# A two-batch transformer layer on one core: planned order and 128-row score tiles, against a fixed job table, 64-row score tiles and sums on GpSimd

### Which function is being tuned?

```python
# 16 heads of 8 channels; B, T = 2, 256; context of 512 keys x 64 channels
x = layernorm(x + attn(x))     # A: self-attention, all heads share one key and one value of 8 channels
x = layernorm(x + xattn(x, ctx))  # B: causal self-attention of 256 keys, plus C: attention over the 512 context keys
x = layernorm(x + ffn(x))      # 8 experts, top 2

def attn: softmax(q k^T) v, then Wo                    # q scaled by 8 ** -0.5
def xattn: (softmax(causal(q k^T) * s) v + softmax(qc kc^T * s) vc) @ Wp
def ffn:
    comb = top-2 softmax gate, 8 weights for each token, 6 of them zero
    for e in range(8):
        a, b = split(x @ W1[e].T + b1[e])              # 2 x 256 columns
        out += ((a * sigmoid(b)) @ Wo.T + bo) * comb[e]
```

### What does the change do?

The list from `plan()` goes; each engine gets a fixed sequence of jobs, with the PSUM tile named in it (three `w`, two `t`, one `y`, no `m`).

- A score matmul reads 48 rows (51 with the shift) of one head at partition 0 or 64, in place of 128 rows. The query tiles have no zero halves any more.
- In B and C the unit of the second scores is 128 queries of a pair of heads with all keys, in place of 256 queries; a matmul has 128 columns in place of 512 or 256. The same holds for `PV` of B and C.
- The context keys are stacked by 12 DMAs from the split parts, without selecting matmuls and ScalarE copies.
- Experts are done in pairs: one 1024-column tile, one tanh and one product for two. 12 of the 16 weighted sums, 9 of the 16 splits of maxima, three of the splits of projections, and all normalisations are on GpSimd.
- After the second attention the chain of projection, norm and gate runs for 128 tokens at a time, and so does the end.

```diff
-def plan():
...
+ORDER = {
+    "pe": """
+        JQA0:w0 JKA0:w1 VA:w2 JKA1:w0 RQA00:t0 RKA0:w1 JQA1:w0 SA011:w1 SA010:w2 RQA01:t0 SA031:w2 SA020:w1 RKA1:w0 RQA10:t1
...
+    "sp": """
+        w0 w1 w2 w3 w4 w5 w6 w7 K00 K10 K02 K12 mA00 bb mA01 K01 K11 K03 K13 K05 K15 K04 K14 mA10 mA11 mC000 mC001 mB00 mC010
...
-                        last = nc.tensor.matmul(o[:], q_pairs_a[:, 4 * g + h, q0 + qt * P:q0 + (qt + 1) * P],
-                                                k_stack_a[:, b, :, :].rearrange("p i k -> p (i k)"), start=True, stop=True)
...
-                        last = nc.tensor.matmul(o[:], q[:, qt * P:(qt + 1) * P],
-                                                k_stack_c[:, pair, b * TC:(b + 1) * TC], start=True, stop=True)
...
+                elif kind == "SA":
+                    _, b, p, i = job
...
+                    o = take(slot, job)
+                    for a in range(QT):
+                        last = nc.tensor.matmul(o[:, a * T:(a + 1) * T], q_stack["A"][half(i), p, q0 + a * P:q0 + (a + 1) * P],
+                                                k_stack_a[half(i), b, :], start=True, stop=True)
...
+                elif kind == "SC":
+                    _, b, q, p, i = job
...
+                    give(nc.tensor.matmul(o[:], q_stack["C"][half(i), p, q0 + q * P:q0 + (q + 1) * P],
+                                          k_stack_c[half(i), p, b * TC:(b + 1) * TC], start=True, stop=True), job)
...
-                        for n in range(2):
-                            k0 = b * TC + (2 * (j // 2) + n) * P
-                            last = nc.tensor.matmul(o[:, n * 512:(n + 1) * 512], k_stack_c[:, pair, k0:k0 + P],
-                                                    q_heads[part][:, b, pair, :, :].rearrange("p i q -> p (i q)"),
-                                                    start=True, stop=True)
...
+                elif kind == "UC":
+                    _, b, q, p = job
...
+                    for kt in range(4):
+                        for i in range(2):
+                            c0 = i * 512 + kt * P
+                            last = nc.tensor.matmul(o[:, c0:c0 + P], k_stack_c[half(i, KROW), p, b * TC + kt * P:b * TC + (kt + 1) * P],
+                                                    q_stack["C"][half(i, KROW), p, q0 + q * P:q0 + (q + 1) * P],
                                                     start=True, stop=True)
...
+                elif kind == "PC":
...
+                    for kt in range(4):
+                        for j in range(4):
...
+                            last = nc.tensor.matmul(y_open[32 * j:32 * j + VW, c * P:(c + 1) * P],
+                                                    v_c[:, 4 * b + kt, VD * head:VD * head + VW], probs[:, u, c0:c0 + P],
+                                                    start=(kt == 0), stop=(kt == 3), tile_position=(0, 32 * j))
...
+                elif kind == "K":
+                    _, i, t = job
...
+                    row = HALF * i + D * t
+                    sp.dma_start(k_stack_c[row:row + D, :, :], part_c[half(i, HALF), TERM_PART_K[t], :]).then_inc(s_kc, 16)
...
+                elif kind == "aP":
+                    _, b, q, e = job
...
+                    for m in range(2):
+                        to = dst if e + m == 0 else weighted[:, m, :]
+                        ins = G.tensor_scalar(to, src[:, m, :], gate["comb"][:, 2 * b + q, e + m:e + m + 1], None, ALU.mult)
+                    link(ins)
+                    if e:
+                        link(G.tensor_tensor(dst, dst, weighted[:, 0, :], ALU.add))
+                    G.tensor_tensor(dst, dst, weighted[:, 1, :], ALU.add).then_inc(s_gated["pool"], 1)
+                    pool.wait_ge(s_gated["pool"], nth[job])
```

More of the change, by code:

```diff
@@ L66 @@
-COSTS = {"SA": (0.23, 0.66), "SB": (0.28, 0.55), "SC": (0.34, 0.66), "MS": (0.0, 0.92), "MT": (0.16, 0.32),
[6 rows of a table removed]
[L73 to L81, removed]
-def plan():
[L95 to L209, removed]
-            rank = t - urgency(q[at[n]], t)
-            if best is None or rank < best[0] - 0.01:
-                best = (rank, t, n)
-        _, t, n = best
-        s = streams[n][at[n]]
-        at[n] += 1
-        if s[0] in "SU":
-            ahead[0] += heads[s[0] + s[1]] * (1 if s[0] == "S" else -1)
-        key = {"S": "S", "U": "U", "PV": "P"}.get(s[0])
-        pe, rest = COSTS[key + s[1] if key else "RS " + s[1] if s[0] == "RS" else s[0]]
-        if pe:
-            free_at["pe"] = t + pe
-        eng = EVICT[s[1]] if s[0] == "RS" else reader.get(s[0], "dve")
-        end = t + pe
-        if s[0] != "PV" or s in closes:
-            end = max(end, free_at[eng]) + rest
-            free_at[eng] = end
-        r = "y" if s in closes else "wt"[s[2] % 2] if s[0] == "F" else "w" if s[:2] == ("RS", "kA") else region.get(s[0])
-        if r:
-            used[r] = used[r][1:] + [end]
-        done[s] = last_of[n] = end
-        out.append(s)
@@ L241, in build @@
[L241 to L247 removed]
+    order = {e: jobs(text) for e, text in ORDER.items()}
+    nth, engine_of = {}, {}
@@ new lines, in build @@
+    for e, listed in order.items():
+        seen = {}
+        for job, _ in listed:
+            seen[job[0]] = seen.get(job[0], 0) + 1
+            nth[job] = seen[job[0]]
+            engine_of[job] = e
+    groups = [("A", b, g) for b in range(B) for g in range(2)] + [("B", b, q) for b in range(B) for q in range(QT)]
+    groups += [("C", b, q, g) for b in range(B) for q in range(QT) for g in range(2)]
+    mb_of = {g: n for n, g in enumerate(groups)}
+    nth_on = {e: {job: n for n, (job, _) in enumerate(listed)} for e, listed in order.items()}
@@ new lines, in build @@
+    tanhs = [job for job, _ in order["act"] if job[0] == "th"]
+    products = [job for job, _ in order["dve"] if job[0] == "f"]
+    seconds, last_part = [], {}
+    for job, _ in order["dve"]:
+        if job[0] in ("nB", "nC"):
+            if job[1:] in last_part:
+                seconds.append(job[1:])
+            last_part[job[1:]] = job[0][1]
+    split_no = {}
+    for e in ("dve", "pool"):
+        listed = [job for job, _ in order[e] if job[0] in ("sA", "sB", "sC")]
+        split_no.update({job: n + 1 for n, job in enumerate(listed)})
@@ new lines, in build @@
+    nth_second = {chunk: n + 1 for n, chunk in enumerate(seconds)}
+    nth_var = {}
+    for p, kind in (("A", "zA"), ("X", "zX"), ("O", "oX")):
+        tiles = [2 * job[1] + (job[2] if len(job) > 2 else 0) for job, _ in order["dve"] if job[0] == kind]
+        nth_var.update({(p, t): n + 1 for n, t in enumerate(tiles)})
+    units = [job for job, _ in order["act"] if job[0] in ("EA", "EB", "EC")]
+    unit_of = {job: n for n, job in enumerate(units)}
+    values = [job for job, _ in order["pe"] if job[0] in ("PA", "PB", "PC")]
@@ new lines, in build, with maxima_of, split_job, value_job @@
+    value_no = {job: n + 1 for n, job in enumerate(values)}
+    def maxima_of(g):
+        if g[0] == "A":
+            return [("MA", g[1], 4 * g[2] + n, i) for n in range(4) for i in range(2)]
+        if g[0] == "B":
+            return [("MB", g[1], g[2], n, i) for n in range(4 if g[2] else 2) for i in range(2)]
+        return [("MC", g[1], g[2], 4 * g[3] + n, i) for n in range(4) for i in range(2)]
+    def split_job(g):
+        return ("s" + g[0],) + g[1:]
+    def value_job(unit):
+        kind, b = unit[:2]
+        if kind == "EA":
+            return ("PA", b, unit[2] // 4, 1)
+        if kind == "EB":
+            return ("PB",) + unit[1:]
+        return ("PC", b, unit[2], unit[3] // 2)
@@ new lines, in build @@
+        xpb = dict.fromkeys("AXO", sb("xpb", [P, NT, C]))
+        z = dict.fromkeys("AXO", sb("z", [P, NT, C]))
+        stats = {p: sb(f"stats_{p}", [P, NT, 6]) for p in "AXO"}
+        mv = {p: sb(f"mv_{p}", [P, NT, 2]) for p in "AXO"}
+        rstd = {p: sb(f"rstd_{p}", [P, NT, 1]) for p in "AXO"}
+        fin = x_sb
+        gT = sb("gT", [P, NT, HF])
+        b1_sb = gT[0:E, 0:2, :].rearrange("e t n -> e (t n)")
+        b1_room = sb("b1_room", [P, 3, 2 * HF], BF16)
+        b1_part = b1_room[0:E]
@@ new lines, in build @@
+        warm, zero = sb("warm", [P, 1]), sb("zero", [P, 1])
+        gate = {k: sb(f"gate_{k}", [P, NT, n]) for k, n in (
+            ("nmax", 1), ("sum", 1), ("rsum", 1), ("exp", 8), ("score", 8), ("top", 8), ("tsum", 1), ("rtop", 1),
+            ("index", 8), ("half", 2), ("both", 1), ("one0", 8), ("one1", 8), ("comb", 8))}
+        gate_i = sb("gate_i", [P, NT, 8], U32)
+        tanh_b = part_c[:].rearrange("p r n -> p (r n)").bitcast(F32).rearrange("p (r n h) -> p r n h", r=NTANH, n=2)
+        gated = [val_c[:, 2 * n * HF:2 * (n + 1) * HF].rearrange("p (n h) -> p n h", n=2) for n in range(2)] + [first[0][:, 0:2 * HF].rearrange("p (n h) -> p n h", n=2)]
@@ L381, in wait_emptied, with last_max, gated_kind, wait_gated @@
             eng.wait_ge(free[r], k + 1)
-        def y_slot(part, b, g):
```

(186 more changed lines are left out.)

1289 lines of the change are left out of this document (677 added, 612 removed), and 6 rows, old and new, of the table COSTS.

### Where does the old version spend its time?

The page is one execution under the profiler, slowest core; times in us unless marked ns, Lnnn a source line. Parts: engine busy times, 40 slices in busy tenths (PEclk is TensorE's granted clock), DMA queues, the critical chain, the costliest instruction groups (busy, mean ns, idle before and its releaser), DMA issues.

```text
span 238.3 us, 3881 instructions
## 1 busy us (share of the span) xinstructions
PE 202.9 (85%) x1366; PEld 93.8 (39%) x1366; DVE 168.1 (71%) x455; ACT 118.7 (50%) x162; POOL 38.6 (16%) x111
## 2 busy tenths in 40 slices
PE   3998789866787896899898899999999999889942
PEld 3741143344544231254454232454354443334321
DVE  7826986844768239389796998986742588997762
ACT  3473065556870572655868882647865423233210
POOL 5596992002000000002000000010000020001111
PEclk9999999999859889999999999999999999999995
DMA  5500000000000202003000200000000000000000
GB/s 143 181 3 0 2 3 2 2 3 6 0 1 19 74 0 91 3 1 92 0 3 2 88 3 2 0 6 1 3 2 4 0 0 0 1 3 11 11 0 22
DMA packets 2826, 4.70 MB, mean 20 GB/s; under 512 B 376, under 2 KB 1328, under 8 KB 2808
## 3 DMA queue, kind: packets, MB, share of 16 engines
q1 hardware_dynamic: 2808, 4.46, 6.5%
HBM read 4.02 MB, written 0.26 MB: 18 GB/s over the span
## 4 chain that ended last, share of the span: by engine, by line
PE 56%; DVE 27%; ACT 6%; issue 5%; DMA 3%; POOL 1%; SPq 1%; POOLq 0%; DVEq 0%; ACTq 0%
DVE mneg L797 15%; PE y L610 12%; PE t L443 6%; PE t L576 4%; PE t L683 4%; PE w L489 3%; PE w L683 3%; DVE gated L928 2%; PE w L477 2%; PE t L625 2%; PE w L484 2%; PE t L565 2%; PE t L502 2%; PE t L558 1%; PE m L697 1%
## 5 line engine op out<-in xcount | busy, mean ns | idle before, releaser
L797 DVE TENSOR_REDUCE mneg<-w 128x1 f32<-128x512 f32 (+2 forms) x128 | 77.8, 651 | 32.0 <-PE w L486 12.6
L995 ACT ACTIVATE probs<-t 128x1024 f32<-128x1024 f32 x48 | 48.3, 1024 | 31.2 <-PE t L558 16.6
L1126 POOL TENSOR_SCALAR rstd<-mv 128x2 f32<-128x2 f32 (+1 forms) x8 | 1.8, 222 | 186.8 <-DVE mv L735 186.8
L489 PE MATMUL w<-k_stack_c,q_heads_C 128*128 128x512 bf16 x64 | 23.1, 385 | 4.9 <-DVE mneg L797 4.2
L610 PE MATMUL y<-probs,v_c 128*32 128x256 f32 x256 | 19.4, 389 | 0.0
L576 PE MATMUL t<-q_heads_C,k_stack_c 128*128 128x512 bf16 x64 | 19.2, 381 | 0.0
L477 PE MATMUL w<-k_stack_a,q_pairs_a 128*128 128x512 bf16 x32 | 15.7, 512 | 3.3 <-DVE mneg L797 3.2
L683 PE MATMUL w<-w1T,xT 128*128 128x512 f32 x32 | 16.8, 608 | 0.9 <-DVE gated L928 0.9
L1016 ACT ACTIVATE k_stack_c<-t,row_ones 128x1024 bf16<-128x1024 f32 x8 | 8.6, 1112 | 16.9 <-PE t L443 16.9
L683 PE MATMUL t<-w1T,xT 128*128 128x512 f32 x32 | 16.5, 596 | 0.0
L993 ACT ACTIVATE probs<-t 128x768 f32<-128x768 f32 x16 | 12.7, 813 | 5.5 <-PE t L570 5.2
(11 more groups left out here) (181 smaller groups left out, 340.5 us busy)
## 6 DMA issues: line engine op xcount, KB each, us to landing
w1T<-in_w1T SPq DMA_DIRECT2D x8, 256.0 KB, 3.0
rest<-in_rest SPq DMA_DIRECT2D x1, 772.0 KB, 7.8
bias_row<-in_rows SPq DMA_DIRECT2D x1, 384.0 KB, 6.6
ctx_room<-in_ctx SPq DMA_DIRECT2D x1, 320.0 KB, 6.5
first<-in_first SPq DMA_DIRECT2D x1, 262.5 KB, 2.9
out<-rest SPq DMA_DIRECT2D x4, 64.0 KB, 1.5
first<-in_first SPq DMA_DIRECT2D x1, 128.0 KB, 2.7
q_pairs_a<-mrow SPq DMA_DIRECT2D x8, 6.0 KB
```

Of the source, the lines that this page charges most:

```text
L489: last = nc.tensor.matmul(o[:], q[:, qt * P:(qt + 1) * P], k_stack_c[:, pair, b * TC:(b + 1) * TC], start=True, stop=True)
L797: emptied(V.tensor_reduce(out=dst, in_=src, axis=AX.X, op=ALU.max, negate=True), s)
L995: ins = A.activation(dst, o[:], ACT.Exp)
```

### What were the times without the change?

| what | before |
|---|---|
| time, median of 3 runs | 243.67 us (241.29 to 246.01) |
| profiled execution: own time, span | 240.06 us, 238.3 us |
| busy: TensorE matmul, VectorE, ScalarE, GpSimd | 202.9, 168.1, 118.7, 38.6 us |
| TensorE in the first scores (L477, L484, L485, L486, L489) | 15.7 + 9.7 + 7.7 + 9.7 + 23.1 = 65.9 us |
| TensorE in the second scores (L558, L565, L567, L569, L570, L576) | 10.8 + 6.2 + 4.4 + 4.4 + 4.4 + 19.2 = 49.4 us |
| restacking of the context keys: TensorE (L443), ScalarE (L1016) | 5.7, 8.6 us |
| VectorE, weighted sums of the experts (L944, L941) | 13.6 + 1.4 us |
| VectorE, split of the maxima (L804, L806 to L809) | 0.7 + 2.4 + 2.3 + 3.1 + 2.2 = 10.7 us |

### Faster or slower?

New time over old: 1.053, so slower.

| | before | after |
|---|---|---|
| time, median of 10 runs | 243.64 us (237.08 to 246.01) | 252.7 us (248.73 to 265.35) |
| ratio to before | | 1.053, 95% interval 1.039 to 1.066 |
| busy: TensorE, VectorE, ScalarE, GpSimd | 202.9, 168.1, 118.7, 38.6 us | 221.2, 144.1, 107.8, 106.6 us |

The kernel became slower by 5% (by 4% from median to median).

The account below looks back on a forecast made before the run. The prediction took TensorE to bound the kernel, busy 85% of the span. Minus 32, minus 6 and plus 5 us saved 33 us there, 28 reaching the end: 243.7 - 28, about 215 us, range 198 to 236.

Parts of the forecast that it names:

- VectorE comes second at about 145 us: Whole span: VectorE falls from 168.1 us to about 145, below TensorE, so most of TensorE's 33 us saved reaches the end.
- the way to end slower: Experts at the end: small matmuls eat the overlap, 12 GpSimd sums (26 us) set the pace; about 252 us; slower 0.10.
- The selecting matmuls of the context keys go, minus 6 us: Stacking of the context keys: the selecting matmuls on TensorE go, saving 6 us.
- Scores on half the rows save a third of 97 us, minus 32: Score matmuls on TensorE: 64-row neighbours in different halves overlap, saving a third of the 97 us without masks, minus 32.
- almost four at once: Restacking matmuls on 32 rows: 96 of 340 ns make 32.6 us but keep TensorE busy 8.7, so almost four overlap.
- The doubled value instructions cost 5 us: Value products of C: the 256 instructions double in number at half the columns, plus 5 us on TensorE.
- TensorE comes to 170 us: Whole kernel: TensorE's busy time comes to about 170 us after the score, selecting and value terms.
- 28 us reach the end: Whole kernel: of the 33 us saved on TensorE, 28 shorten the time.

### Why was the prediction wrong?

The main cause of the slowdown is the weighted sums of the experts on GpSimd. With them put back on VectorE, and nothing else changed, the kernel took 232.1 us, 0.969 of the time before, where the change as made took 252.7 us, 1.053. The second cause is the stacking of the context keys by twelve DMAs on the queue of the maxima: with ten of them left out the kernel took 239.6 us, 0.997 of before, and with both steps 221.2 us, 0.921.

- *TensorE bounds the kernel, VectorE comes second at about 145 us, and so most of what TensorE saves reaches the end.* This step failed. VectorE came to 144.1 us, in part by luck, since two things that were left out cancel (a copy of the keys, 5.1 us, left it as well, and three splits took 4.5 us longer). But the sum asked only whether it stays below TensorE over the whole span, and left GpSimd out. In the end of the kernel it was GpSimd that set the pace, busy 18.6 and 18.4 of 20 us from 200 to 240 us, where VectorE was busy 6.9 and 6.3. From the last value product to the end it took 62.6 us, against 51.6 before and 44.0 with the sums on VectorE.
- *As the way to end slower: small matmuls and their loads eat the overlap, and twelve sums of 2.2 us on GpSimd, 26 us, set the pace of the experts; about 252 us, one chance in ten.* The sums did set the pace, and the overlap fell short (19.5 of 32 us, below). That the time agrees (252.7) is luck: 26 us stood for some 40, and the wait for the DMAs, 13 us by the run with ten of them left out, was not in it. Four additions of 128x256 at the forecast's own 669 ns would make 2.7 us, and a sum is not four additions. A multiplication by a per-row weight took 924 to 948 ns there, an addition 724, so a sum takes 3.5 us with its gaps, and the twelve, three of which have one addition less, some 40 us. On VectorE the two instructions of a sum take 0.5 us each. The 40 us stand beside 32 expert steps that TensorE runs in 0.86 + 0.22 us each at the full clock, some 35 us; with the norms, gates and residuals that GpSimd also has to do there, it was on the chain from 203.2 to 251.9 us. By the Trainium skill (GPSIMD Engine Reference, 4.1 Engine selection) elementwise work belongs on VectorE, with GpSimd about twice as slow for two inputs and roughly at line rate for one. The trace agrees on the choice and not on the second figure: with one tensor input GpSimd's 924 ns stand against VectorE's 353 for the same 128x256 multiplication.
- *The selecting matmuls of the context keys go, minus 6 us.* They went, but what took their place had no price in the sum. The twelve DMAs of 128 KB went at 42 to 69 GB/s by the slices of the profile from 26 to 53 us, on the queue that also carries the maxima of the first attention. Two transfers of maxima on the chain took 7.12 and 8.60 us, against 1.90 before, and the first projection of the second attention started at 71.0 us in place of 56.2. With ten key DMAs left out it started at 59.0. By the Trainium skill (DMA: Bandwidth & Descriptors, Queues, rings and completion order) each DMA engine takes the descriptors of one queue in order. The waits agree with that, but no run tells it from a sharing of the DMA engines.
- *Scores on half the rows save a third of 97 us, minus 32.* The overlap is real, but the term was too large: with the sums on VectorE and ten key DMAs left out, the scores took 77.3 us in place of 96.8, so 19.5. The second scores, whose halves are neighbours in one tile, went from 40.6 to 28.7. The first went from 56.2 to 48.6, because on the chain their matmuls alternate with VectorE, which has to empty each tile (0.62 us of matmuls, then 0.70 us of maxima, in the first attention as before). The "almost four at once" for matmuls on 32 rows, on which the term leaned, was a misreading: count times mean over busy time is 1.8 even for the second scores of the first attention before (64 of 299 ns in 10.8 us), each of which reads all 128 rows. On the chain twelve of the 32-row matmuls took 0.76 us and four of those with 128 rows and as many columns 0.45, so they went 1.8 times as fast. Half-row tiles in the kernel before, for the context and the second scores of the first attention, brought no gain at all: 245.8 us, 1.024 of before; the lower clock lasted longer there (some 37 us between 40 and 220 us, against 10 before), so what the tiles would bring at the clock of before stays open.
- *The doubled value instructions cost 5 us, and TensorE comes to 170 us.* With the sums on VectorE and ten key DMAs left out, the three groups of value products took 35.1 us in place of 35.7, so this cost nothing. But TensorE as a whole came down from 202.9 to 195.6 us there, and not to 170 (in the profiled execution of the change it was 221.2 us, with a granted clock of 0.82). The sum took the savings of groups from the engine's busy time, and the groups overlap: all groups of matmuls together took 258.0 us before and 233.6 in that run, so 24.4 us less in the groups made 7.3 us less for the engine.
- *28 us reach the end.* What the middle of the kernel gained was 14 us (116.7 in place of 130.5), half of that: there TensorE was busy 111.2 us in place of 117.8 and idle 5.6 in place of 12.7. How much of it belongs to the tiles and how much to the new order, no run tells. In the change as made, the beginning gave back 13 and the end 11.

### What carries over to other kernels?

When work moves to an engine that looks idle over the whole span, price it in the stretch where it will run: the instructions of one item by the rows of that engine, times the items, against what the bounding engine needs in the same stretch. Price each operation by its own form, since an addition's time says little about a multiplication by a per-row factor (0.72 and 0.92 us here). Don't subtract the busy time of a group from that of its engine where groups overlap: here 24 us less in the groups were 7 us less for the engine. When matmuls and copies are replaced by DMAs, look at what else is on that queue and whether a small transfer behind them is awaited by the chain.

### What was not expected of the hardware?

**VectorE and GpSimd in each other's way.** In the beginning, VectorE's splits of the first projections, from float32 to bf16 in SBUF (start, length, engine and line). Before:

```profile
6.19 0.35 DVE L724 TENSOR_SCALAR part_q<-left_q,first 128x256 bf16<-128x256 f32 x1
```

After:

```profile
6.53 1.74 DVE L753 TENSOR_SCALAR part_q<-left_q,first 128x256 bf16<-128x256 f32 x1
...
9.16 0.95 DVE L753 TENSOR_SCALAR part_k<-left_k,zero 128x256 bf16<-128x256 f32 x1
...
11.83 2.83 DVE L753 TENSOR_SCALAR part_k<-left_k,zero 128x256 bf16<-128x256 f32 x1
```

The same instruction takes 0.95 to 2.83 us in place of 0.35 (0.35 to 0.49 in all four of them before), all three on the chain. GpSimd was busy with fills, masks and additions all through that time; in the kernel before it waited until VectorE's first splits were done, and started again at 8.36 us. GpSimd was held up as well: one of its additions took 1.76 us in that time, where the same one took 0.45 before. These some 4.5 us are in the changed kernel and in the three runs made from it alike, so no run tells what they cost, and that GpSimd is the cause is read from the times alone. By the Trainium skill (SBUF — State Buffer, SBUF: two separate sides) VectorE in a two-port mode and GpSimd share a pair of ports that one of them holds for a whole instruction. The 0.95 us agree with that, beside an instruction of GpSimd of 1.08; the 1.74 and 2.83 us are longer than any one of its instructions in their time (at most 0.65 and 1.76 us), so there VectorE would have waited for several in a row, and no run shows in which mode it ran.

**The clock with a busy TensorE.** A window of the changed kernel:

```profile
120.00:140.00 20.00, 20.00 (x181) 10.08 (x173) 7.66 (x13) 7.15 (x9) 3.04 (x10) 0.50 0.01 3
```

TensorE is busy in the records for all of 20 us, and the granted clock is 0.50, the lower level of 1.2 GHz, throughout. The experiments made from the changed kernel have stretches at that level too, shorter (0.50 from 80 to 100 us with the sums on VectorE, TensorE busy 18.0 of 20 us). The records call a matmul busy from start to modelled end, at either level, so a busy TensorE need not be a fast one. By the Trainium skill (Trainium Kernel Development and Optimization, Performance Expectations) matmul busy time is a bad metric for how close a kernel is to its limit, because matmuls are pipelined; the overlap of TensorE's groups, 258.0 us in 202.9, agrees with that. Nor does the granted clock tell all: in the profile before it reads 1.00 for the first 40 us, but twelve selecting matmuls take 1.46 us at 11.55 us and 0.83 at 120.89. What sets the level here stays open.
